# The subtraction of the softmax maximum moved from GpSimd to VectorE in three blocks

## The diff under test

In blocks 0 to 2 the subtraction of the maximum moves from GpSimd's program (step 5 behind the block) to VectorE's (step 4), directly behind the maximum and ahead of the statistics and the strain subtraction of that step. The last block's order stays.

```diff
-SUB_AT = (5, 5, 5, 5)
+SUB_AT = (4, 4, 4, 4)
...
-            def less_maximum(b, q):
-                pool.wait_ge(max_done, 2 * b + 2)
-                e = by_offset(b, q)
-                nc.gpsimd.tensor_tensor(e, e, maxima(b, q), ALU.subtract).then_inc(sub_done, (q.stop - q.start) // 2)
...
-                if (b := due(step, SUB_AT)) is not None and b < TB - 1:
-
-                    less_maximum(b, head_halves(b)[-1])
...
-                nc.vector.tensor_tensor(e, e, maxima(b, q), ALU.subtract).then_inc(sub_done, 1)
+                nc.vector.tensor_tensor(e, e, maxima(b, q), ALU.subtract).then_inc(sub_done, (q.stop - q.start) // 2)
...
-                    if b == TB - 1:
-                        less_maximum(b, head_halves(b)[0])
+                if (b := due(step, SUB_AT)) is not None:
+                    less_maximum(b, head_halves(b)[0])
```

## What the kernel has to compute

```python
strain = disp_win - disp[:, :, :, None, :]          # 64 offsets, 16 heads, 16 features
fused = strain @ strain_fused_w.T + strain_fused_b
bond_feats, damage_feats = (fused[..., :BD], fused[..., BD:])
bond_logits = (gelu(bond_feats + pos_feat) @ bond_out_w.T)[..., 0]
damage = sigmoid((gelu(damage_feats) @ damage_out_w.T)[..., 0] + damage_out_b)
logits = where(cmask, bond_logits - damage * 10.0, -inf)
weights = softmax(logits, axis=-1)
out = einsum('bhtw,bhtwd->bhtd', weights, val_win)
...
x = layernorm(x + out @ c_proj_w.T)
x = layernorm(x + ffn(x))
```

## Baseline

| Engine | busy us | share of the span | 58 to 78 us | 100 to 120 us | 140 to 160 us |
|---|---|---|---|---|---|
| TensorE (matmul) | 174.5 | 77% | 11.18 | 16.38 | 16.34 |
| VectorE | 150.6 | 67% | 19.86 | 13.57 | 14.61 |
| ScalarE | 148.6 | 66% | 16.09 | 17.50 | 17.51 |
| GpSimd | 144.4 | 64% | 19.96 | 16.82 | 18.16 |

### Its profile

One profiled execution on the slowest core, in us unless ns is written; L12 is line 12 of the kernel. 1 busy time (PEld: TensorE's weight loads), 2 busy tenths in 40 slices (PEclk: granted clock), 3 DMA queues, 4 the chain that ended last, 5 costly groups with the idle time before them and its releaser, 6 DMA issues.

```text
span 225.6 us, 3715 instructions; the slowest of 8 cores (221.9 to 225.6 us)
## 1 busy us (share of the span) xinstructions
PE 174.5 (77%) x1360; PEld 101.0 (45%) x1360; DVE 150.6 (67%) x209; ACT 148.6 (66%) x116; POOL 144.4 (64%) x107
## 2 busy tenths in 40 slices
PE   6738798648737199965999998399999576984792
PEld 6533254323303045321575443046546575872791
DVE  3399985999999949999563999956364720234102
ACT  2369999869589967996989699699982232000020
POOL 5799999997799939969993999799300000001000
PEclk9988799988799769996799999859999969697589
DMA  5999294369901320000125000002500026000000
GB/s 116 237 328 321 82 200 69 94 137 195 188 17 59 109 110 3 1 3 0 40 62 180 23 3 1 1 15 83 186 23 3 14 79 175 14 0 23 3 0 23
DMA packets 14710, 18.17 MB, mean 81 GB/s; under 512 B 836, under 2 KB 12900, under 8 KB 14692
## 3 DMA queue, kind: packets, MB, share of 16 engines
q1 hardware_dynamic: 14420, 17.67, 30.5%
q10 hardware_dynamic: 272, 0.26, 0.4%
HBM read 12.42 MB, written 5.51 MB: 79 GB/s over the span
## 4 chain that ended last, share of the span: by engine, by line
PE 27%; DVE 26%; issue 20%; DMA 9%; POOL 7%; SPq 3%; DVEq 1%; POOLq 0%; ACT 0%
DVE ring L582 12%; PE lg_ps L818 8%; POOL ring L514 5%; PE sum_ps L923 3%; DMA now<-features 3%; DMA band<-band_scratch 2%; DVE mx L629 2%; PE turn_ps L847 2%; PE sum_ps L865 2%; DMA band_scratch<-E_ 2%; DVE lt_ps L574 2%; DMA features<-band 2%; PE sum_ps L831 2%; DVE pt_sb L640 1%; PE lg_ps L930 1%
## 5 line engine op out<-in xcount | busy, mean ns | idle before, releaser
L514 POOL TENSOR_TENSOR ring<-past,now 128x896 f32<-128x896 f32 (+7 forms) x64 | 125.2, 1996 | 4.1 <-PE lg_ps L818 4.0
L377 ACT ACTIVATE ring<-ring,posb 128x2048 f32<-128x2048 f32 (+7 forms) x64 | 117.5, 1893 | 2.1 <-POOL ring L514 2.1
L582 DVE TENSOR_TENSOR ring<-past,now_ps 128x1152 f32<-128x1152 f32 (+7 forms) x64 | 80.5, 1274 | 12.4 <-PE lg_ps L818 7.2
L818 PE MATMUL lg_ps<-ring,small 128*32 128x512 f32 (+14 forms) x512 | 68.8, 633 | 3.2 <-ACT ring L377 3.2
L529 POOL TENSOR_TENSOR rstd<-ve,minus_half 128x1 f32<-128x1 f32 x8 | 4.4, 552 | 67.9 <-DVE ve L669 67.9
L818 PEld LDWEIGHTS lg_ps<-ring,small 128*32 128x32 f32 x512 | 11.7, 114 | 25.0 <-issue 13.4
L407 ACT ACTIVATE hT<-sum_ps 128x512 f32<-128x512 f32 x4 | 2.4, 588 | 29.2 <-PE sum_ps L910 29.2
L395 ACT ACTIVATE th<-lt_ps,half_bias 128x256 f32<-128x256 f32 x16 | 7.5, 466 | 20.6 <-DVE lt_ps L574 20.6
L665 DVE BATCH_NORM_STATS2 stats<-sum_ps 128x6 f32<-128x256 f32 x8 | 3.4, 429 | 19.7 <-PE sum_ps L923 17.0
L923 PE MATMUL sum_ps<-w,hT 128*128 128x256 f32 x64 | 15.4, 390 | 0.0
L640 DVE COPY pt_sb<-now_ps 128x512 f32<-128x512 f32 x4 | 2.7, 689 | 17.0 <-PE now_ps L847 17.0
(11 more groups left out here) (118 smaller groups left out, 223.2 us busy)
## 6 DMA issues: line engine op xcount, KB each, us to landing
band<-band_scratch SPq DMA_DIRECT2D x8, 512.0 KB, 4.8
band_scratch<-E_ SPq DMA_DIRECT2D x4, 512.0 KB, 11.1
past<-features SPq DMA_DIRECT2D x4, 512.0 KB, 10.1
band_scratch<-E_ SPq DMA_DIRECT2D x16, 128.0 KB
w<-w1T SPq DMA_DIRECT2D x1, 1024.0 KB, 9.5
w<-w2T SPq DMA_DIRECT2D x1, 1024.0 KB, 12.0
past<-features SPq DMA_DIRECT2D x4, 256.0 KB, 6.0
now<-features SPq DMA_DIRECT2D x4, 224.0 KB, 10.6
```

Of the source, the lines that this page charges most:

```text
L377: nc.scalar.activation(v, v, ACT.Gelu, bias=posb[:, u:u + 1]).then_inc(gelu_done, 1)
L514: nc.gpsimd.tensor_tensor(to, before, at, ALU.subtract).then_inc(diff_pool, 1)
L582: nc.vector.tensor_tensor(to, before, at, ALU.subtract).then_inc(diff_dve, 1)
L818: ins = nc.tensor.matmul(lg_ps[r % 2][32 * hg:32 * hg + 32, :].rearrange("p (h t) -> p h t", h=HPG)[:, :, lo:P], wlog[:, s, :], ring[:, g ...
```

## Expected

VectorE was taken to set the pace where the change acts: 3 x 1.25 = 3.75 us added, less about 0.6 us for ScalarE's idle time, leaves 3.15 us on 226.75 us. Forecast 229.9 us, between 226.5 and 231.2 us.

## Measured

The edit cost 1.9% of the run time.

The change makes the kernel slower: 231.56 us, the median of 4 runs (231.01 to 231.78), against 226.74 us. The ratio is 1.0189, with a 95% interval of 1.0158 to 1.022, so about 4.3 us by the ratio and 4.8 us by the medians. The profiled execution took 231.01 us; the span of its slowest core, now core 2, is 229.3 us.

The account below looks back on a forecast made before the run.

Parts of the forecast that it names:

- VectorE paces the blocks: Blocks 0 to 2: VectorE, busy 19.86 of 20 us around block 0's maximum, passes each added subtraction on as 1.25 us delay.
- the tanh alone: Block 1: ScalarE, idle 1.79 us ahead of a tanh, waits for VectorE's turn of the logits, which moves 1.25 us later.
- GpSimd's relief is spent on waiting: GpSimd waits for VectorE's statistics, 2.37 us idle in block 1, so its saved 1.90 us partly go into longer waiting.
- The strongest way to the other side: GpSimd's strain subtractions pace the blocks: each gains 0.65 us, giving 224.8 us; faster by over 0.3% had chance 0.10.
- 1.25 us a subtraction: Blocks 0 to 2: VectorE's whole subtraction of 1024 elements, estimated at somewhat under twice the 0.691 us of 512 elements.
- 0.6 us taken off: Later in a block: ScalarE's idle time behind TensorE absorbs about 0.6 us of the summed 3.75 us.

## Afterwards

### Why the prediction was right in direction and too low in size

**The main cause.** The rise is VectorE's added time, in a queue that other engines wait for. On one core VectorE's order got longer by 2.44, 1.37 and 1.30 us in blocks 0, 1 and 2, together 5.1 us, read from the maximum to the instruction behind the subtraction. The median span of the eight cores rose by about as much, from 223.4 to 228.6 us; that the sums agree so well is in part chance, as block 1 cost more than that and block 2 less. With VectorE subtracting in block 0 alone, the median core lost 2.46 us from block 0's maximum to block 1's and nothing from there to block 2's. With the three subtractions taken off GpSimd and put nowhere, the kernel took 0.9988 (0.9951 to 1.0024) of its old time, so the 1.90 us saved on GpSimd three times were worth nothing, and all of the loss came from what VectorE took on.

**VectorE paces the blocks: right for the time, with another path in block 1.** The prediction said that VectorE has no slack in block 0, and that in blocks 1 and 2 the turn of the logits and the statistics stand behind the maximum in its order. After the change the two subtractions of blocks 1 and 2 stand in the chain that ended last, between maximum and statistics, and ScalarE's wait ahead of the tanh grew from 1.79 to 3.14 us. But before the change the chain of block 1 ran through GpSimd on all eight cores, with its subtraction of 1.90 us in it. By that chain alone the relief should have paid, and it gained nothing. With the subtraction left out on both engines the chain of block 1 runs through VectorE's maximum and normalisation on five of the eight cores, which suggests that this way was nearly as long. Nor is it the tanh alone, which the prediction named, that sets block 1. With VectorE's subtraction one step later, behind the turn of the logits, ScalarE waited only 1.95 us ahead of the tanh, and the kernel still took 1.024 (1.0185 to 1.0295) of its old time. There TensorE waited for VectorE's normalisation, 5.34 us on one core, against 3.6 us before and 5.0 us in the change, and in the changed kernel the chain of block 1 goes that way on all eight cores.

**GpSimd's relief is spent on waiting: right.** GpSimd waits in order for VectorE's statistics: its idle time there went from 2.37 us on the slowest core before to 3.62 us on the slowest one after. The strongest way to the other side was that GpSimd's strain subtractions pace the blocks, which would give 224.8 us. It falls with the kernel that leaves the three subtractions out on both engines, at 0.9988 of the old time.

**1.25 us a subtraction: wrong in block 0.** This is the term that was mis-sized. The 1.25 us, worked out from the half of 0.691 us, is right where GpSimd idles (1.22 to 1.23 us in blocks 1 and 2), and wrong in block 0, where it took 2.28 to 2.40 us on the eight cores. There GpSimd goes on with its strain subtractions, and the two operations, both from SBUF (the on-chip memory) to SBUF with two inputs there, don't run side by side: VectorE's starts its work when GpSimd's is done, and GpSimd's next one takes 3.06 us in place of 2.1. When GpSimd was made to idle until VectorE's subtraction was done, that subtraction took 1.23 us there too, and the projection that TensorE waits for came 1.08 us sooner behind the maximum. What would have shown it ahead of time is in the trace of before: GpSimd was busy for 19.96 of the 20 us around block 0's maximum, while in blocks 1 and 2 it idled behind the maximum.

The Trainium skill has this on the page "SBUF — State Buffer", section "SBUF: two separate sides": VectorE, with two inputs from SBUF, and GpSimd, when it reads SBUF, share a pair of ports as an exclusive lock, "whichever [...] starts first gets the pair for the whole instruction", and the other blocks. The trace agrees: 61.19 to 63.3 us for GpSimd, then VectorE until 64.37 us, then GpSimd again. The strain subtractions of VectorE take one input from PSUM (the memory that TensorE writes), and they take 1.35 us beside a busy GpSimd both before and after.

**A start under the end of the maximum: left out.** The subtraction needs the maximum complete and starts some 0.1 us behind it, where the next instruction used to start a little ahead of its end. That is why 1.23 us of work cost 1.30 to 1.37 us.

**0.6 us taken off: wrong in the sum.** The prediction expected ScalarE's idle time later in a block to absorb some of it. From the maximum of block 1 to that of block 2 the median core lost 1.97 us, more than VectorE's 1.37. Up to the first GELU of the feed-forward layer (`hT`) the delay was 1.25 us, up to the second statistics 2.24 us. Between them TensorE's granted clock stayed longer near its lower level (1.2 GHz, half of full speed). TensorE's idle time ahead of turning the normalised tokens grew in block 1 from some 3.6 to 5.0 us on all cores. These are three stretches of 5 us from the start of block 1's maximum on core 0, first before, then after; the number behind GpSimd's count is the granted clock.

```profile
100.53:105.53 5.00, 1.86 (x17) 0.35 (x16) 4.81 (x8) 3.12 (x2) 2.76 (x3) 1.00 0.01 3
105.53:110.53 5.00, 4.52 (x23) 2.49 (x27) 4.88 (x7) 4.81 (x5) 5.00 (x4) 0.66 0.00 0
110.53:115.53 5.00, 5.00 (x45) 3.25 (x41) 3.33 (x3) 4.99 (x4) 5.00 (x3) 1.00 0.21 62
```

```profile
103.90:108.90 5.00, 1.86 (x17) 0.36 (x16) 4.70 (x7) 3.27 (x2) 1.22 (x3) 1.00 0.01 3
108.90:113.90 5.00, 3.15 (x13) 1.07 (x14) 5.00 (x8) 3.56 (x3) 5.00 (x3) 0.55 0.00 0
113.90:118.90 5.00, 5.00 (x33) 2.70 (x33) 2.60 (x2) 4.96 (x6) 4.94 (x3) 0.77 0.14 40
```

In the third stretch the clock was back at full on five of eight cores before (0.80 to 0.85 on the other three), and on none after (0.71 to 0.83). Before, those three cores took 41.0 to 41.3 us from block 1's maximum to block 2's, and the other five 39.7 to 40.3 us; after, all took 41.8 to 42.4 us. So on cores that had the lower clock already block 1 cost some 0.9 us: idle time did take up part of VectorE's 1.37 us, and what goes with the clock outweighed it. From block 2's maximum to block 3's the median core lost only 0.88 us of its 1.30, and 0.4 us came back behind that. That the clock is what made block 1 dearer is read from these rows; no run isolated it.

**The time.** 229.9 us was forecast, with 231.2 us as the upper end; 231.56 us was measured, 0.36 us above it; by the ratio it is 231.0 us, just inside. The sum of 3 x 1.25 = 3.75 us, less 0.6 us, stands against 2.44 + 1.37 + 1.30 = 5.1 us. In the profiled executions the slowest core lost only 3.7 us: that of before had spent 50.1 us behind the last block's first maximum, where the median core spent 47.2 us; after, none spends over 47.5 us. That core of before hid some of the loss, so it is in part luck that the forecast was not further off.

### What to carry to other kernels

Before work is moved between VectorE and GpSimd, look which of the two ends the waits of the others, and how close the next way behind the longest is: here 5.7 us taken off GpSimd, three times 1.90, gained nothing, though one of the three subtractions stood in the chain that ended last, and some 3.7 us of quicker work on VectorE cost 5.1. An operation with both inputs in SBUF is costed with what GpSimd does at that moment: 1.23 us beside an idle GpSimd, 1.7 to 2.8 us beside a busy one, and GpSimd's own operation is held up by about 1 us too. Making GpSimd wait for such an operation cost nothing here that could be measured: with 2.12 us of idle time put into it in block 0 the kernel took 1.0157 (1.0102 to 1.0212) of the old time, against 1.0189 without.

### What the runs showed of the hardware that was not expected

Two operations of VectorE and GpSimd that both read two inputs from SBUF took turns. VectorE's subtraction of 1024 elements took 1.22 to 1.23 us in all 40 places where it met an idle GpSimd (blocks 1 and 2 of the change on eight cores, and blocks 0 to 2 with GpSimd made to wait in block 0). It took 2.28 to 2.40 us in block 0 of the change, and 2.67 to 2.79 us in block 0 and 1.72 to 1.75 us in blocks 1 and 2 where it stood one step later in VectorE's order. GpSimd's strain subtraction of 896 elements, 2.1 us as a rule, took up to 3.09 us where VectorE's was between two of them, and at most 2.22 us on every core where it was not.

A longer idle time of TensorE in block 1, 5.0 in place of 3.6 us, went with a lower granted clock in the 10 us around it, 0.55 and 0.77 in place of 0.66 and 1.00 on one core. The idle time alone does not settle the clock: three of the eight cores had 0.50 to 0.52 and 0.80 to 0.85 there before the change too, behind 3.6 to 3.7 us of idle time.
